# Three of the transposes of a Swin layer written as matmuls against the identity

## The chip, the cores and the metric

The kernel runs on 1 core of one Trainium2 chip. The metric is the device time of one execution in microseconds (us); the profiler's span, from the first to the last record, is a little shorter. Engines are named as in the profile: PE is TensorE's matmul, PEld its weight load, DVE VectorE, ACT ScalarE, POOL GpSimd, SP SyncE.

## The reference

Four layers follow one another on 48 channels. Only the first is touched by the change:

```python
# L0: x is (16, 48, 16, 16) -> 256 tokens of 48 channels per image, six Swin blocks
y = _ln(tokens, en_g, en_b)
for i in range(6):                                  # odd blocks are shifted by 4
    h = window_partition(roll(_ln(y, n1_g, n1_b)))  # 8x8 windows of 64 tokens
    q, k, v = (h @ qkvw.T + qkvb)                   # 6 heads of 8
    a = softmax(q * SCALE @ k.T + relative_bias (+ mask if shifted))
    y = y + roll_back(window_reverse((a @ v) @ pw.T + pb))
    y = y + gelu(_ln(y, n2_g, n2_b) @ f1w.T + f1b) @ f2w.T + f2b
y = _ln(y, fn_g, fn_b);  out = y + conv3x3(y)
```

Behind it come a layer of window mixing with sedenion-structured weights and an MLP, a dynamic depthwise convolution, and a gated scan with four directions. All data of the first layer is float32.

## The kernel before, in words

The kernel is written by hand, with one instruction stream per engine and semaphores between them. The order of each stream is fixed by the code; there is no planner.

The first layer treats the 16 images in 8 chunks of two, and six blocks: 48 slots (SLOTS), numbered n, with n % 8 the chunk and n // 8 the block. The blocks with odd number are shifted. The tokens of a chunk lie as 128 partitions x 4 tiles x 48 channels in `x_all`. A software pipeline over k runs through the slots: in pass k TensorE works on slot k (windows_T, project_qk, scores of the first half), k-1 (second half of the scores, attention, values_T), k-2 (proj, transpose_z, fc1) and k-3 (fc2). The order within a pass stands at L1575 to L1607:

bias and scores (second half) - proj - windows_T - fc2 - probs_T - project_v, project_qk - bias (first half) - transpose_z - probs_T (second half) - scores (first half) - values - fc1 - values_T.

Projections have channels on the partitions and the normalised tokens have tokens on the partitions, so TensorE turns the data round several times in each pass:

- windows_T(n), L1348 to L1364: two operations of 128x128 that turn `za`, the first normalised tokens, into `y_ps` (the PSUM bank named narrow). In a shifted block the second operand is a permutation, `perms[:, 0]`, in the others `ident`. ScalarE scales the result into `xa` (L1080), from which q, k and v are projected.
- probs_T(n, u), L1429 to L1438: six operations for each half, of the exponentials `d`.
- values_T(n), L1458 to L1473: two operations of 128x128 that turn `on`, the divided attention output. VectorE copies the result into `oT` (L651) for proj (L1483).
- transpose_z(n), L1487 to L1496: two operations on `zb`, the second normalised tokens.
- final_T(c), L1534 to L1543: two operations for each of the 8 chunks on `zf`, the last normalised tokens, against the permutation `perms[:, 1]`; ScalarE and VectorE write the result into the padded image `ypad` (L1130, L719), from which the 3x3 convolution (L1552) reads. final_T runs in passes 48, 49 and behind the pipeline.

VectorE's order in a pass (L743 to L805) is: reciprocal `rd` and the division into `on` (L632, L642), `oT`, `za`, the residual sums, the maxima of the scores `mx` (L613), the differences `d` (L626), `zb`, `v`, `k`, the squares, the maxima of the first half (L613 on scores_a) and their difference. Work that only some passes have stands at the end: tables and centring of weights for the next block, and in the last block the statistics of the final norm (L700, L704, L710) and the signs of the next layer's weights (L790).

Of the kernel before, what the change touches and what calls it, by code (L numbers as in the profile page):

```python
# [19 lines left out]
FIN_BANK, CONV_BANK, BACK_BANK = (0, 1, 2, 3, 2, 3, 2, 3), (0, 1, 4, 5), (6, 2, 7, 3)  # L20
# [56 lines left out]
def build(nc, x_tok, wpack, rpb_raw, mask_in, ident_in, ident2_in, en_in, fn_in,  # L77
          conv_in, sed_in, sign_in, l1_in, l2_in,
          front_in, taps_in, gates_in, l3_in, spread_in, out):
    with ExitStack() as ctx:  # L80

        def sb(name, shape, dt=F32):
            return ctx.enter_context(nc.sbuf_tensor(name, shape, dt))
# [10 lines left out]
        def l0(name, shape, dt=F32):  # L94
            return l0_memory.enter_context(nc.sbuf_tensor(name, shape, dt))
# [13 lines left out]
        ident = sb("ident", [128, 128])  # L109
# [27 lines left out]
        perms = l0("perms", [128, 2, 128])  # L137
# [10 lines left out]
        for s in range(2):  # L148
            t = Step()
# [111 lines left out]
        def live(n):  # L261
            return 0 <= n < SLOTS

        def shifted(n):
            return n // CHUNKS % 2 == 1
# [20 lines left out]
        B8 = [t[:, i, :] for t in (*sc_bank, hid_bank, y_bank, z_bank) for i in range(t.shape[1])]  # L286
# [7 lines left out]
        def tokens_of(e, h):  # L294
            return slice(128 * (2 * e + h), 128 * (2 * e + h) + 128)
# [1051 lines left out]
        def _(pe):  # L1347
            def windows_T(n):  # L1348


                if not live(n):
                    return
                t = st[n % 2]
                pe.wait_ge(z1_ready, n + 1)
                if n >= 2:
                    pe.wait_ge(x1_ready, n - 1)
                cols = y_ps[:, 0:256].rearrange("p (v b k) -> p b v k", v=2, b=2)
                for b in range(2):
                    z = t.za[:, 2 * b:2 * b + 2, :].rearrange("p u c -> p (u c)")
                    if shifted(n):  # L1360
                        op = pe.transpose(cols[:, b], z, perms[:, 0])
                    else:
                        op = pe.transpose(cols[:, b].rearrange("p v (y i) -> p y v i", y=2), z, ident[:])
                op.then_inc(pe_wT, 1)  # L1364

            def project_qk(n):
# [91 lines left out]
            def values_T(n):  # L1458

                if not live(n):  # L1460
                    return
                t = st[n % 2]
                pe.wait_ge(on_ready, n + 1)
                cols = y_ps[:, 0:256].rearrange("p (k x i) -> p k x i", k=4, x=4)
                for v in range(2):
                    if not shifted(n):
                        dst = cols[:, :, 2 * v:2 * v + 2].rearrange("p k x i -> p k (x i)")
                    elif v == 0:
                        dst = cols[:, :, 1:3].rearrange("p k x i -> p k (x i)")
                    else:  # L1470
                        dst = cols[:, :, 0:4:3]
                    op = pe.transpose(dst, t.on[:, 2 * v:2 * v + 2, :].rearrange("p u c -> p (u c)"), ident[:])
                op.then_inc(pe_oT, 1)  # L1473

            def proj(n):
# [58 lines left out]
            def final_T(c):  # L1534

                pe.wait_ge(zf_ready, c + 1)
                if c >= 4:
                    pe.wait_ge(y_act, c - 1)
                    pe.wait_ge(y_dve, c - 1)
                for b in range(2):  # L1540
                    z = zf[:, c % 4, 2 * b:2 * b + 2, :].rearrange("p u c -> p (u c)")
                    op = pe.transpose(B8[FIN_BANK[c]][:, 128 * b:128 * b + 128], z, perms[:, 1])
                op.then_inc(pe_fin, 1)  # L1543

            def conv(e, kys=(0, 2)):
# [29 lines left out]
            for k in range(SLOTS + 3):  # L1575
                bias(k - 1, 1)
                proj(k - 2)
                scores(k - 1, 1)
                windows_T(k)
                if k == 50:  # L1580
                    conv(0, (2,))
# [16 lines left out]
                if k == 48:  # L1598
                    final_T(0)
                    final_T(1)  # L1600
                values_T(k - 1)
                if k == 48:
                    final_T(2)
                    final_T(3)
# [15 lines left out]
            for e in range(4):  # L1620
                bank = B8[CONV_BANK[e]]
                pe.wait_ge(norm_ready, e + 1)
                for h in range(2):
                    pe.transpose(bank[:, 128 * h:128 * h + 128], z1[:, e, h, 0:128], ident[:])
                    for r in range(2):
                        op = pe.matmul(bank[64 * r:64 * r + 64, 256 + 64 * h:320 + 64 * h].rearrange("p (y x) -> p y x", x=4),
                                       z1[:, e, h, 128:192], later[:, :, r], start=True, stop=True)
# [3 lines left out]
            for m in range(6):  # L1631
                for a in range(6):
                    first = 768 * a + 128 * m
                    op = pe.matmul(B8[m // 2][:, 256 * (m % 2):256 * (m % 2) + 256], sed_w[:, first:first + 128], xs[:, a, :],
                                   start=(a == 0), stop=(a == 5))
# [3 lines left out]
            for e in range(4):  # L1639
                dst = B8[4 + e][:, 0:8 * C].rearrange("p (i h c) -> p i h c", h=2, c=C)  # L1640
                for h in range(2):
                    for j in range(2):
                        op = pe.matmul(dst[:, 2 * j:2 * j + 2, h], hs[:, j, tokens_of(e, h)], l1w[0:96, V_PROJ + 96 * j:V_PROJ + 96 * j + 96],
                                       start=True, stop=True)
# [44 lines left out]
            for tap in range(4):  # L1689
                op = pe.matmul(B8[5][0:112, 8 * tap:8 * tap + 8], l2w[0:64, U_W2 + 112 * tap:U_W2 + 112 * (tap + 1)], t2[:],  # L1690
                               start=True, stop=True)
# [398 lines left out]
```

## Time and profile before

| | |
|---|---|
| median of 3 runs | 987.27 us (987.24 to 991.51) |
| the profiled execution | 987.27 us, span 985.4 us, mean granted clock 0.865 |
| PE busy | 796.8 us (81%), 7978 records |
| PEld busy | 535.5 us (54%), 7980 records |
| DVE busy | 794.4 us (81%) |
| ACT busy | 574.2 us (58%) |
| POOL busy | 244.6 us (25%) |

The page's busy line, in 40 equal slices of some 24.6 us (a digit is tenths of busy time; PEclk tenths of the full clock):

```profile
PE   3799999999999999999999979798667655543544
DVE  8788889988888998888999965744459998989842
PEclk8699999999999999999999998799768765565656
```

The first layer lasts from the start to about 612 us, the first 25 digits. In the rows of a later section a matmul record has a duration that includes its way through the array, so that records following one another overlap in time: the rate at which they go through is read from the starts of neighbouring groups, the mean duration isn't that rate. The form "128*128 128x96" means weights of 128 rows and 128 columns and a moving operand of 128 partitions and 96 columns. "x4" is the number of records merged into one row. A bracket at the end of a row tells how long the engine sat idle before it, and which instruction ended that.

### The profile page before, as it was taken

Reading aid. Unit: us, or ns where it says so; the run is one execution under the profiler, and the core shown is the slowest. Engines: PE = TensorE matmul, PEld = TensorE weight load, DVE = VectorE, ACT = ScalarE, POOL = GpSimd, SP = SyncE. Lnnn points to the kernel's source line nnn. Section 1 sums busy time; section 2 is a strip of 40 time slices with the busy share of each in tenths; the row PEclk is TensorE's granted clock in tenths of the full one; section 3 lists DMA queues with packets and bytes.
Section 4 is the critical chain, followed back from the end, with each engine's and each line's share of the span. In section 5 each row is a group of like instructions: output and inputs, shape, how many; then the busy total and the mean of one; then the engine's idle time right before and its main releaser. Section 6 shows DMA issues by size and latency. Waiting matters only on the chain.

```text
span 985.4 us, 20394 instructions
## 1 busy us (share of the span) xinstructions
PE 796.8 (81%) x7978; PEld 535.5 (54%) x7980; DVE 794.4 (81%) x2001; ACT 574.2 (58%) x859; POOL 244.6 (25%) x272
## 2 busy tenths in 40 slices
PE   3799999999999999999999979798667655543544
PEld 1577877877777777777777764483111111121222
DVE  8788889988888998888999965744459998989842
ACT  2277777677777777777766663214667636555002
POOL 6122222222222222222222211571201221124100
PEclk8699999999999999999999998799768765565656
DMA  8200000000000000002000000100005666556300
GB/s 225 65 1 3 1 2 2 2 1 3 1 2 2 2 2 1 3 1 103 1 3 2 1 2 4 46 1 0 2 0 97 129 128 126 95 100 128 80 0 17
DMA packets 11621, 34.13 MB, mean 35 GB/s; under 512 B 1879, under 2 KB 4359, under 8 KB 11271
## 3 DMA queue, kind: packets, MB, share of 16 engines
q0 software_dynamic: 5904, 21.24, 11.4%
q1 hardware_dynamic: 5623, 11.60, 4.0%
q8 instruction: 64, 1.05, 0.4%
q14 instruction: 30, 0.25, 0.1%
HBM read 10.81 MB, written 0.79 MB: 12 GB/s over the span
## 4 chain that ended last, share of the span: by engine, by line
PE 62%; DVE 22%; issue 5%; ACT 5%; POOL 2%; DMA 2%; POOLq 0%; SPq 0%; DVEq 0%; ACTq 0%
PE narrow L1453 5%; PE wide L1376 4%; PE scores_a L1425 4%; PE scores_b L1425 4%; PE last L1530 4%; PE scores_a L1412 3%; PE scores_b L1436 3%; PE scores_b L1412 3%; PE scores_a L1436 3%; PE narrow L1483 3%; DVE prod L991 3%; DVE prod L999 2%; PE last L1526 2%; PE wide L1516 2%; PE last L1503 2%
## 5 line engine op out<-in xcount | busy, mean ns | idle before, releaser
L376 POOL TENSOR_TENSOR stb<-stb,neg_half 128x4 f32<-128x4 f32 x48 | 48.4, 1007 | 253.2 <-DVE stb L679 253.2
L1104 ACT ACTIVATE d<-d 128x768 f32<-128x768 f32 x96 | 80.6, 839 | 18.4 <-DVE d L626 17.9
L1453 PEld LDWEIGHTS narrow<-v,pt 128*64 128x64 f32 x2304 | 78.7, 137 | 13.4 <-issue 13.4
L1453 PE MATMUL narrow<-v,pt 128*64 128x54 f32 x2304 | 84.9, 224 | 0.1
L371 POOL TENSOR_TENSOR sta<-sta,neg_half 128x4 f32<-128x4 f32 x48 | 48.9, 1018 | 104.8 <-DVE sta L566 104.8
L1111 ACT ACTIVATE pt<-scores_a 128x768 f32<-128x768 f32 x48 | 38.9, 810 | 56.6 <-PE scores_a L1436 56.6
L1120 ACT ACT_TABLE_LOAD x47 | 60.3, 1283 | 0.8
L1104 ACT ACT_TABLE_LOAD x46 | 59.0, 1283 | 0.8
L613 DVE TENSOR_REDUCE mx<-scores_a 128x12 f32<-128x768 f32 x48 | 46.0, 958 | 16.7 <-PE scores_a L1425 16.7
L1700 PE MATMUL scores_b<-xb,gates_w 128*32 128x512 bf16 x192 | 25.7, 543 | 40.4 <-DVE yo L1013 31.7
L1120 ACT ACTIVATE ga<-wide 128x512 f32<-128x512 f32 x48 | 28.7, 598 | 48.2 <-PE wide L1516 48.2
L607 DVE COPY v<-narrow 64x96 f32<-64x96 f32 x192 | 48.9, 255 | 8.6 <-PE narrow L1388 6.6
L1530 PE MATMUL last<-wts,ga 128*128 128x48 f32 x384 | 55.5, 268 | 0.0
L626 DVE TENSOR_TENSOR d<-scores_a,mx 128x384 f32<-128x384 f32 x96 | 53.0, 553 | 1.7
L1376 PE MATMUL wide<-xa,wts 113*120 113x256 f32 x192 | 53.1, 401 | 0.8 <-ACT xa L1080 0.8
L1530 PEld LDWEIGHTS last<-wts,ga 128*128 128x128 f32 x384 | 51.5, 195 | 0.0
L626 DVE TENSOR_TENSOR d<-scores_b,mx 128x384 f32<-128x384 f32 x96 | 49.1, 553 | 1.7
L471 POOL DMA_DIRECT2D gsum<-mag x28 | 25.3, 903 | 100.9 <-ACT gate L1241 72.7
L594 DVE TENSOR_TENSOR k<-wide,fn_gb 120x768 f32<-120x768 f32 x48 | 46.0, 958 | 2.7 <-PE wide L1376 1.3
L613 DVE TENSOR_REDUCE mx<-scores_b 128x12 f32<-128x768 f32 x48 | 45.7, 953 | 1.1 <-PE scores_b L1425 0.4
L991 DVE TENSOR_TENSOR prod<-gate,hst 128x288 f32<-128x288 f32 x112 | 46.0, 451 | 0.3
L1425 PE MATMUL scores_a<-k,q 24*64 24x192 f32 x768 | 42.2, 334 | 1.4 <-DVE k L594 1.4
(330 smaller groups left out, 2168.2 us busy)
## 6 DMA issues: line engine op xcount, KB each, us to landing
gsum<-mag POOLq DMA_DIRECT2D x14, 512.0 KB, 4.6
ysum<-yo POOLq DMA_DIRECT2D x7, 768.0 KB, 5.8
ysum<-xd POOLq DMA_DIRECT2D x6, 768.0 KB, 5.8
gsum<-mag POOLq DMA_DIRECT2D x14, 256.0 KB, 4.7
wts<-in_wpack SPq DMA_DIRECT2D x6, 442.0 KB, 7.6
sed_w<-in_sed_in SPq DMA_DIRECT2D x1, 2304.0 KB, 8.0
graw<-in_gates_in SPq DMA_DIRECT2D x1, 1152.0 KB, 5.1
x_all<-in_x_tok SPq DMA_DIRECT2D x8, 96.0 KB, 2.9
```

Of the source, the lines that this page charges most:

```text
L371: pool.tensor_tensor(st[n % 2].sta[:, 1], st[n % 2].sta[:, 0], neg_half[:, 0:TILES], ALU.pow).then_inc(rstd1, 1)
L613: dve.tensor_reduce(st[n % 2].mx[:, u], sc_bank[u][:, :, 0:SC].rearrange("p r (g m) -> p r g m", m=N), AX.X, ALU.max).then_inc(mx_ready[u], 1)
L626: dve.tensor_tensor(t.d[:, u::2, 3 * r:3 * r + 3, :], s, mx, ALU.subtract).then_inc(d_ready[u], 1)
L991: dve.tensor_tensor(prod[:, n], gates, neighbours(x - 1), ALU.mult).then_inc(dve_step, 1)
L1104: act.activation(d, d, ACT.Exp).then_inc(p_ready[u], 1)
L1120: act.activation(t.g1[:], hid_bank[:, :, 0:256], ACT.Gelu).then_inc(g1_made, 1)
L1376: op = pe.matmul(hid_bank[0:120, part, 0:256], w[0:WIN, col:col + 120], t.xa[0:WIN, :], start=True, stop=True)
L1412: pe.matmul(dst, ident2[:], rhs, start=(part == 0), stop=(part == 1))
L1425: op = pe.matmul(sc_bank[u][64 * b:64 * b + 64, r, 192 * v:192 * v + 192], t.q[rows, cols], t.k[rows, :, cols], start=False, stop=True, sk ...
L1436: op = pe.transpose(sc_bank[u][:, v, 128 * h:128 * (h + 1)], t.d[:, 2 * v + u, 2 * h:2 * h + 2].rearrange("p h m -> p (h m)"), ident[:])
L1453: op = pe.matmul(y_ps[64 * b:64 * b + 64, q * VO:(q + 1) * VO], t.pt[:, q, h, 64 * b:64 * b + 64], t.v[:, q, b, h * VO:(h + 1) * VO], star ...
L1530: op = pe.matmul(z_ps[:, col:col + C], t.g1[:, u, 128 * b:128 * b + 128], w[:, W_2A:W_2A + C], start=False, stop=True, skip_group_check=True)
```

## The change

In windows_T, values_T and final_T the call of `pe.transpose(out, data, identity_or_permutation)` becomes `pe.matmul(out, data, identity_or_permutation, start=True, stop=True)`, with the same three operands. The other transposes of the kernel (probs_T, transpose_z, back and those of the later layers) stay as they are. Order, semaphores, buffers and the other engines' code are the same.

```diff
@@ windows_T @@
                     if shifted(n):
-                        op = pe.transpose(cols[:, b], z, perms[:, 0])
+                        op = pe.matmul(cols[:, b], z, perms[:, 0], start=True, stop=True)
                     else:
-                        op = pe.transpose(cols[:, b].rearrange("p v (y i) -> p y v i", y=2), z, ident[:])
+                        op = pe.matmul(cols[:, b].rearrange("p v (y i) -> p y v i", y=2), z, ident[:], start=True, stop=True)
                 op.then_inc(pe_wT, 1)
@@ values_T @@
-                    op = pe.transpose(dst, t.on[:, 2 * v:2 * v + 2, :].rearrange("p u c -> p (u c)"), ident[:])
+                    op = pe.matmul(dst, t.on[:, 2 * v:2 * v + 2, :].rearrange("p u c -> p (u c)"), ident[:], start=True, stop=True)
                 op.then_inc(pe_oT, 1)
@@ final_T @@
-                    op = pe.transpose(B8[FIN_BANK[c]][:, 128 * b:128 * b + 128], z, perms[:, 1])
+                    op = pe.matmul(B8[FIN_BANK[c]][:, 128 * b:128 * b + 128], z, perms[:, 1], start=True, stop=True)
                 op.then_inc(pe_fin, 1)
```

## Rows read from the trace of the kernel before

**Rows 1.** Windows: stretch, length, busy PE, PEld, DVE, ACT, POOL (records), clock, DMA, GB/s.
```profile
245.00:345.00 100.00, 97.74 (x1196) 77.27 (x1189) 87.61 (x204) 74.25 (x101) 22.87 (x26) 1.00 0.01 2
520.00:560.00 40.00, 37.21 (x478) 29.04 (x478) 37.23 (x91) 26.85 (x36) 11.90 (x13) 1.00 0.01 2
```

**Rows 2.** Waits, 45 to 445 us: who waited for whom, total us, times, longest.
```profile
DVE mx L613 <- PE scores_a L1425: 12.2, 35, 1.4
...
PEld narrow L1472 <- DVE on L642: 9.2, 14, 1.5
...
PE narrow L1472 <- DVE on L642: 4.4, 10, 1.1
```

**Rows 3.** Timeline of PE, one regular step: start, us, record, count.
```profile
295.07 0.38 PE L1472 MATMUL narrow<-ident,on 128*128 128x128 f32 x2
295.29 0.32 PE L1412 MATMUL scores_b<-bias_hm,ident 128*128 128x384 bf16 x1
...
297.40 0.44 PE L1361 MATMUL narrow<-perms,za 128*128 128x128 f32 x2
297.67 0.36 PE L1526 MATMUL last<-wts,gb 128*128 128x96 f32 x2
...
299.62 0.58 PE L1388 MATMUL narrow<-wts,xa 113*128 113x96 f32 x4
300.04 1.05 PE L1376 MATMUL wide<-xa,wts 113*120 113x256 f32 x4
300.93 0.33 PE L1412 MATMUL scores_a<-bias_hm,ident 128*128 128x384 bf16 x1
...
306.22 0.38 PE L1472 MATMUL narrow<-ident,on 128*128 128x128 f32 x2
```

**Rows 4.** Timeline of DVE in the same step.
```profile
303.49 0.96 DVE L613 TENSOR_REDUCE mx<-scores_a 128x12 f32<-128x768 f32 x1 [0.27 <-PE scores_a L1425]
```

**Rows 5.** Timelines of PE and DVE, a step of the sixth block.
```profile
549.63 0.44 PE L1472 MATMUL narrow<-ident,on 128*128 128x128 f32 x2 [0.92 <-DVE on L642]
...
558.24 0.96 DVE L613 TENSOR_REDUCE mx<-scores_a 128x12 f32<-128x768 f32 x1 [0.24 <-PE scores_a L1425]
...
562.05 0.44 PE L1472 MATMUL narrow<-ident,on 128*128 128x128 f32 x2 [0.91 <-DVE on L642]
```

**Rows 6.** Groups by form: busy us, mean ns of one | idle before, releaser.
```profile
L1526 PE MATMUL last<-wts,gb 128*128 128x96 f32 x192 | 38.5, 283 | 0.0
...
L1472 PE MATMUL narrow<-ident,on 128*128 128x128 f32 x96 | 20.1, 291 | 19.7 <-DVE on L642 19.7
```

**Rows 7.** Timeline of PE near 27 us, and windows at the layer's start and end.
```profile
26.28 1.95 PE L1376 MATMUL wide<-xa,wts 113*120 113x256 f32 x4
28.02 0.53 PE L1412 MATMUL scores_a<-bias_hm,ident 128*128 128x384 bf16 x1
...
25.00:30.00 5.00, 5.00 (x26) 3.71 (x24) 3.00 (x8) 2.48 (x4) 1.78 (x2) 0.59 1.00 280
...
40.00:45.00 5.00, 5.00 (x32) 3.57 (x31) 2.81 (x8) 1.26 (x2) 1.01 (x1) 0.50 0.00 0
45.00:50.00 5.00, 5.00 (x21) 3.82 (x20) 3.85 (x10) 2.14 (x5) 0.60 (x1) 0.54 0.00 2
...
590.00:595.00 5.00, 5.00 (x24) 4.23 (x24) 2.50 (x7) 1.13 (x2) 1.26 (x2) 0.50 0.00 0
```

**Rows 8.** The chain that ended last, pieces in order: start, us, what.
```profile
23.53 0.69 PE narrow L1363 x2
...
584.70 0.23 PE scores_a L1542 x2
...
589.27 0.69 PE narrow L1472 x2
589.96 0.85 PE scores_b L1542 x4
...
601.71 0.44 PE scores_b L1542 x4
...
611.66 0.38 PE scores_b L1542 x2
```

## The prediction, made before the changed kernel ran

> **What bounds the kernel now.** I read the busy shares of the page first, then the windows of the first layer, then who waited for whom, then one step record by record, and last the chain that ended last around the start and the end of that layer. The three edited functions run only in this first layer (to about 612 us of the 985.4), so nothing behind it can change but by a shift.
>
> In the layer's middle TensorE is busy 97.7 of 100 us at clock 1.00, VectorE 87.6 [rows 1]. Busy can hide waiting, so the waits come next: from 45 to 445 us (some 35 steps) TensorE sat idle for `on` only 4.4 us (its weight loads 9.2), while VectorE waited for the scores 12.2 us, in 35 cases of 35 [rows 2]. One regular step then decides it: from values_T (L1472) at 295.07 to the next at 306.22 are 11.15 us, filled record behind record [rows 3], and VectorE stands waiting for TensorE within it [rows 4]. Any TensorE time added in a regular step lengthens the step.
>
> Some steps are longer: in the sixth block values_T comes at 549.63 and at 562.05, 12.42 us apart, with 0.92 us of TensorE idle for `on` [rows 5]. That looks like room. The loop has to be followed round, though: values_T starts, TensorE runs without a gap through the scores, which end near 558.2; VectorE waits 0.24 us for just these (558.24) [rows 5] and then does its work until `on` is ready for the next values_T. Both values_T and windows_T lie between the start of that loop and the scores, so time added to them is not swallowed by the idle ahead of `on`: that idle lies in the part behind the scores, which holds neither. The same holds of the stalls at the block changes, where VectorE's extra work (tables, centring) also stands behind the scores.
>
> **The change, part by part.** All three edits are the same: a transpose becomes a float32 matmul with the same operands. It removes one MATMUL record and one weight load per operation and adds two of each: values_T now has 96 records for 96 operations (48 steps, two each), whereas the float32 matmul of L1526, also 96 operations, has 192 [rows 6]. No wait, no transfer and no buffer changes. 96 operations change in windows_T, 96 in values_T, 16 in final_T.
>
> Price of one now: values_T's pair takes from 295.07 to 295.29, 0.22 us, so 0.11 each [rows 3]; windows_T's pair 0.27 (297.40 to 297.67). Price of one after: no float32 matmul of 128 columns with 128x128 weights is to be seen in the layer, so it is bounded. By columns: L1376 puts four records of 256 columns through from 300.04 to 300.93, 0.22 us each [rows 3], so 0.11 for 128 columns and 0.22 for an operation. By weight loads: L1388 puts four records of only 96 columns through in 0.42 us (299.62 to 300.04), 0.105 each [rows 3], or 0.21 an operation. The two bounds nearly meet. I take 0.22, that is +0.11 an operation and +0.22 a pair. The low end is 0.20 an operation, +0.09; the far end is the busy time per operation, in which nothing of a load overlaps: 38.5 / 96 = 0.40 for L1526 against 20.1 / 96 = 0.21 for L1472 [rows 6], +0.19.
>
> At half clock the columns take twice that: L1376's four records start at 26.28 and the next group at 28.02, 0.435 us each [rows 7], so +0.22 an operation and +0.44 a pair.
>
> Which pairs lie on the path, and at what clock? windows_T(0) is off it: VectorE's embedding sets the end until 23.5 us, and TensorE idles meanwhile. From the chain: windows_T(1) at 23.53 is on it, then values_T(0) (39.7) and windows_T(2) (43.9), then values_T(47) at 589.27, all where the clock is near half; the first and the last of these four are shown [rows 8], and the clock beside them [rows 7]. windows_T(3) to (47), 45 pairs, and values_T(1) to (46), 46 pairs, are in the full loop. Of final_T the chain holds one pair at 584.70, two at 589.96 at half clock, two at 601.71 and one at 611.66 [rows 8]; the others are behind ypad writes of ScalarE and VectorE, which take some 1.1 us a chunk, and cost nothing unless those go.
>
> Sum: full clock 45 + 46 + 4 = 95 pairs x 0.22 = 20.9 us; half clock 4 + 2 = 6 pairs x 0.44 = 2.6 us; together 23.5. The profiled execution took 987.27 us (span 985.4), which is also the median of the three shown; 987.3 + 23.5 = 1010.8, so 1011. With the low price 95 x 0.18 + 6 x 0.36 = 19.3, 1006.5; with the far one 95 x 0.38 + 6 x 0.76 = 40.7, 1028.
>
> What is behind the lengthened operations: after values_T ScalarE and VectorE get `oT` 0.22 us later, but the four bias matmuls that TensorE does meanwhile (0.66 us) start later by as much, so proj waits no longer than before. After windows_T, ScalarE's `xa` is late by 0.22 us beside TensorE's own 0.22; between lie fc2 and six transposes. ScalarE waits for TensorE several times in each step and has room.
>
> **The rivals.**
> (a) The columns' price doesn't hold: the doubled weight loads of a full 128x128 stand in line instead of overlapping. For it: the means of single records are long and busy per operation is 0.40 [rows 6]. Against: L1388, with the same doubled loads, has 0.21 start to start [rows 3]. Time 1028.
> (b) The clock. TensorE's granted clock is near 0.5 in 25 to 30, 40 to 50 and 590 to 595 us, each time TensorE had been largely idle before [rows 7]. If matmuls in the place of transposes let it rise earlier or not fall, those stretches, some 25 us of TensorE time on the path (5.5 + 10 + 10), would shrink toward half: 12.5 us back, 1011 - 12.5 = 998. Against: the idle that precedes them is VectorE's work and stays, and at full clock in the loop the transposes do no visible harm: it reads 1.00 [rows 1] with 12 left per step anyhow. The Trainium skill (TensorE: Matmul & The Clock Gate, Part 4: PE-mode transpose) says that transposes don't count as activity in the way matmuls do, by which this rival would come in; the trace neither shows nor excludes it, as no stretch has transposes alone.
> (c) VectorE's longer steps swallow it after all: some 15 steps have a stall ahead of `on`. If half of each added 0.44 us went into them, 15 x 0.22 = 3.3 us would be missing, 1007.5.
> (d) Not slower: VectorE, not TensorE, sets the steps, and the records only look full. Place: the 91 loop pairs, worth 20.0 us, hidden; only the half-clock and final pairs would stay, 3.5 us, so 991, within 0.5%. It decides from the point where VectorE's step is longer than TensorE's plus 0.44. For it: VectorE is 37.2 of 40 us busy in the sixth block [rows 1]. Against: 87.6 of 100 in the regular part is 9.8 of 11.15 us, so 1.35 us of each step would have to be unseen work, and its waits for the scores [rows 2, 4] speak plainly.
> (e) The edit does not do what it says, since a matmul against the identity is built as the transpose it replaces: 987. Against: the two forms differ in record count for the same data type [rows 6].
>
> **How the numbers follow.** My forecast 0.75 (its own range 1006 to 1016, which takes in the low price and a few us of clock phase: the three runs shown differ by 4.3 us), (c) 0.08, (a) 0.07, (b) 0.06, (d) 0.03, (e) 0.01. The range 1004 to 1017 takes in (c) and leaves (a), (b), (d) and (e) out, 0.17 in all. About 0.5%, 4.9 us, is what a measurement of this kernel can tell from no change. Faster by that: 0.01, for no rival ends there. Within: (d) and (e), 0.03. Slower: 0.96.
>
> **What would show it.** L1361, L1363 and L1472 should have twice the records; the gap from values_T to the first bias matmul 0.43 to 0.46 us instead of 0.22, and from windows_T to fc2 0.47 to 0.50 instead of 0.27. The regular step should be 11.6 us instead of 11.15, and the last block's 12.85 instead of 12.42 with the stall ahead of `on` unchanged near 0.9 us; under (c) that stall is smaller. VectorE's wait for the scores should grow. Under (a) the regular step is 11.9 us. Under (b) the windows 25 to 30, 40 to 50 or 590 to 600 show a higher clock; and everything behind the first layer should take the same time as before. The prediction fails if the step length grows by less than 0.35 us or more than 0.55, or if the start or end of the layer moves by more than a few us on its own.

## The result

The changed kernel took 1014.0 us (median of 4 runs, 1012.63 to 1014.74) against 988.0 us (987.24 to 991.51) for the kernel before on the same chip: the ratio is 1.025, with a 95% interval of 1.0227 to 1.0273. It is slower by 26.0 us; 1011 (1004 to 1017) was forecast. The profiled execution took 1012.31 us, its span is 1010.4 us against 985.4.

The page's busy line of the changed kernel:

```profile
PE 826.8 (82%) x8186; PEld 565.8 (56%) x8188; DVE 796.4 (79%) x2001; ACT 573.6 (57%) x859; POOL 244.6 (24%) x272
```

One row of its windows (columns as in [rows 1]):

```profile
245.00:345.00 100.00, 98.02 (x1163) 79.02 (x1161) 83.42 (x194) 70.37 (x95) 21.91 (x25) 1.00 0.01 2
```

TensorE has 208 records more, one for each of the 208 operations, and 30 us more of busy time. The other engines do what they did. In the middle of the layer TensorE stays as full as before, and VectorE falls from 87.6 to 83.4 of 100 us [rows 1]: it waits longer for a slower TensorE. Not for the scores, though, as these waits from 45 to 445 us show (total, times, longest), the first of the kernel before and the other two of the changed one:

```profile
DVE oT L651 <- PE narrow L1472: 6.7, 21, 0.3
...
DVE oT L651 <- PE narrow L1472: 15.5, 33, 0.5
...
DVE mx L613 <- PE scores_a L1425: 11.3, 34, 1.0
```

Its wait for the scores is 11.3 us where it was 12.2 [rows 2]; what has grown is the wait for values_T's result, at the start of the loop.

The answer to [rows 3] is this regular step in the timeline of TensorE of the changed kernel:

```profile
316.61 0.61 PE L1472 MATMUL narrow<-ident,on 128*128 128x128 f32 x4
317.06 0.33 PE L1412 MATMUL scores_b<-bias_hm,ident 128*128 128x384 bf16 x1
...
319.16 0.71 PE L1361 MATMUL narrow<-perms,za 128*128 128x128 f32 x4
319.71 0.36 PE L1526 MATMUL last<-wts,gb 128*128 128x96 f32 x2
319.91 0.57 PE L1530 MATMUL last<-wts,ga 128*128 128x48 f32 x4
...
321.66 0.58 PE L1388 MATMUL narrow<-wts,xa 113*128 113x96 f32 x4
```

values_T now takes 0.45 us to the next group (317.06 - 316.61) instead of 0.22, windows_T 0.55 (319.71 - 319.16) instead of 0.27. What lies between has its old gaps: 2.10 us from the bias matmul to windows_T, where it was 2.11, and 1.95 from fc2 to L1388, as before. The starts of L1503 put the regular step at 11.65 us, where it was 11.15.

Of the long steps in the sixth block, answering to [rows 5], TensorE and then VectorE:

```profile
571.09 0.71 PE L1472 MATMUL narrow<-ident,on 128*128 128x128 f32 x4 [0.92 <-DVE on L642]
571.64 0.33 PE L1412 MATMUL scores_b<-bias_hm,ident 128*128 128x384 bf16 x1
...
580.25 0.96 DVE L613 TENSOR_REDUCE mx<-scores_a 128x12 f32<-128x768 f32 x1 [0.28 <-PE scores_a L1425]
...
584.06 0.71 PE L1472 MATMUL narrow<-ident,on 128*128 128x128 f32 x4 [0.92 <-DVE on L642]
```

The step is 12.97 us (584.06 - 571.09) instead of 12.42, and the idle ahead of `on` is 0.92 us as before. It swallowed nothing.

Where the 25.0 us between the two profiled spans lie, by four marks: the first fc1 on full weights (L1503), its 47th, the first copy of a finished map (L858), and the end.

| stretch | before | changed | difference |
|---|---|---|---|
| start to the first L1503 | 53.62 | 52.66 | -0.96 |
| first to 47th L1503, 46 steps | 530.38 | 554.18 | +23.80 |
| 47th L1503 to L858, the layer's end | 30.43 | 32.96 | +2.53 |
| L858 to the end, the later layers | 370.97 | 370.60 | -0.37 |

### The profile page after: what moved, and what is told of

The parts are those of the page before. It is cut to its first block, busy times and chain, and to the rows that moved or that the text cites. A ratio compares the mean times of both kernels' runs of the same rounds, so it can differ in the third digit from the quotient of the medians.

```text
span 1010.4 us, 20810 instructions
## 1 busy us (share of the span) xinstructions
PE 826.8 (82%) x8186; PEld 565.8 (56%) x8188; DVE 796.4 (79%) x2001; ACT 573.6 (57%) x859; POOL 244.6 (24%) x272
## 4 chain that ended last, share of the span: by engine, by line
PE 63%; DVE 22%; ACT 5%; issue 5%; POOL 2%; DMA 2%; POOLq 0%; SPq 0%; DVEq 0%; ACTq 0%
PE narrow L1453 5%; PE scores_a L1425 4%; PE wide L1376 4%; PE scores_b L1425 4%; PE last L1530 4%; PE scores_b L1412 3%; PE scores_a L1436 3%; PE scores_b L1436 3%; PE scores_a L1412 3%; PE narrow L1472 3%; PE narrow L1483 3%; DVE prod L991 3%; DVE prod L999 2%; PE last L1526 2%; PE wide L1516 2%
## 5 line engine op out<-in xcount | busy, mean ns | idle before, releaser
L1453 PEld LDWEIGHTS narrow<-v,pt 128*64 128x64 f32 x2304 | 78.7, 137 | 13.4 <-issue 13.4
L1453 PE MATMUL narrow<-v,pt 128*64 128x54 f32 x2304 | 84.9, 224 | 0.1
L371 POOL TENSOR_TENSOR sta<-sta,neg_half 128x4 f32<-128x4 f32 x48 | 48.8, 1017 | 115.7 <-DVE sta L566 115.7
L1080 ACT ACTIVATE xa<-narrow,wts 113x256 f32<-113x256 f32 x48 | 27.0, 564 | 52.6 <-PE narrow L1363 27.8
L1530 PE MATMUL last<-wts,ga 128*128 128x48 f32 x384 | 55.5, 268 | 0.0
L1700 PE MATMUL scores_b<-xb,gates_w 128*32 128x512 bf16 x192 | 26.2, 554 | 33.5 <-DVE yo L1013 24.8
L1376 PE MATMUL wide<-xa,wts 113*120 113x256 f32 x192 | 51.6, 392 | 0.8 <-ACT xa L1080 0.8
L1530 PEld LDWEIGHTS last<-wts,ga 128*128 128x128 f32 x384 | 51.5, 195 | 0.0
L1472 PE MATMUL narrow<-ident,on 128*128 128x128 f32 x192 | 32.6, 294 | 19.4 <-DVE on L642 19.4
```

What stands on the lines that cost most here:

```text
L1376: op = pe.matmul(hid_bank[0:120, part, 0:256], w[0:WIN, col:col + 120], t.xa[0:WIN, :], start=True, stop=True)
L1453: op = pe.matmul(y_ps[64 * b:64 * b + 64, q * VO:(q + 1) * VO], t.pt[:, q, h, 64 * b:64 * b + 64], t.v[:, q, b, h * VO:(h + 1) * VO], star ...
L1472: op = pe.matmul(dst, t.on[:, 2 * v:2 * v + 2, :].rearrange("p u c -> p (u c)"), ident[:], start=True, stop=True)
L1530: op = pe.matmul(z_ps[:, col:col + C], t.g1[:, u, 128 * b:128 * b + 128], w[:, W_2A:W_2A + C], start=False, stop=True, skip_group_check=True)
```

## The experiments

### Each edit alone

The three kernels each have one of the three edits of the change.

```diff
# windows_only: windows_T's pe.transpose -> pe.matmul(..., start=True, stop=True); the rest as before
# values_only:  the same in values_T alone
# final_only:   the same in final_T alone
```

> windows_T alone as matmuls (values_T and final_T stay transposes). Theory (each added record takes 0.11 us of TensorE on the path, and the first weight load of the pair, which is not covered behind the scores, is 0.06 us longer): 45 pairs x 0.28 = 12.6 us at full clock, plus some 1.0 at half clock: +13.6 us, about half of the whole; the pair goes from 0.27 to 0.55 us. Rival (the slower work is partly swallowed by VectorE's waits, and the three edits only add up to 25 together because they collide): clearly less than 12 us, or sums that don't add.

> values_T alone as matmuls. Theory: 46 pairs, of which some 28 follow the MLP matmuls directly and have their load covered (+0.22 to 0.23 us) and some 18 come after a stall for `on` (+0.28): 11.4 us, plus some 0.9 at half clock: +12.3 us. The stalls ahead of `on` keep their lengths (0.33, 1.2, 1.08 us beyond the regular gap). Rival (the steps with a stall swallow it): the stalls shrink by up to 0.22 us each and the total is about 8 us.

> final_T alone as matmuls, 16 operations. Theory: four pairs on the path at full clock x 0.22 and two at half clock x 0.44: +1.8 us, up to 2.5 with exposed loads. Rival (they hide behind ypad's writes): 0.

Measured, in us, each against 988.06 for the kernel before on the same chip:

| | median | ratio (95%) | 46 steps | layer's end | later layers |
|---|---|---|---|---|---|
| windows_only | 1004.52 | 1.0175 (1.015 to 1.0199) | +12.26 | +0.15 | +6.17 |
| values_only | 1002.30 | 1.0145 (1.0101 to 1.0189) | +12.72 | -2.83 | +2.45 |
| final_only | 990.90 | 1.0038 (1.0023 to 1.0053) | +1.33 | +2.12 | -0.03 |

By the medians the three add 33.5 us together, 7.5 more than the change does. In the loop they do add: over the first 45 steps windows_only has 12.25 us more than before, values_only 11.15, final_only 0, and the changed kernel 23.52, against a sum of 23.40; by the expectations it was to be 12.6 for the 45 pairs of windows_T and 11.4 for the 46 of values_T. The 1.3 to 1.6 us that values_only and final_only have beyond that lie in the 46th step alone, 12.7 and 12.5 us long instead of 11.15. There the granted clock fell: 0.73 from 590 to 595 us in values_only and 0.69 from 580 to 585 in final_only, where it is 1.00 in the 46th step before. The -2.83 us of values_only are mostly the clock as well, the other way: the first twelve matmuls of the convolution take 2.74 us there, and 5.23 before, in the stretch at half clock. The stalls of values_only keep their length: 0.92 us ahead of `on` in the sixth block, the step 12.69 us where 12.41 was. So the rival of swallowed work falls, and the misfit of the medians lies outside the loop, mostly behind the layer, where no edit is: the later layers took 377.1 us in windows_only and 371.0 before.

Where windows_only lost it shows in the timelines of TensorE, first of the kernel before:

```profile
657.52 2.02 PE L1643 MATMUL wide<-l1w,sed_h 96*128 96x96 f32 x16 [1.30 <-ACT sed_h L1207]
659.38 1.06 PE L1643 MATMUL narrow<-l1w,sed_h 96*128 96x96 f32 x8
...
664.91 0.65 PE L1658 MATMUL wide<-ident,z 128*112 128x128 f32 x4
```

and of windows_only:

```profile
667.24 2.38 PE L1643 MATMUL wide<-l1w,sed_h 96*128 96x96 f32 x16 [1.30 <-ACT sed_h L1207]
669.41 1.92 PE L1643 MATMUL narrow<-l1w,sed_h 96*128 96x96 f32 x8
...
679.54 0.65 PE L1658 MATMUL wide<-ident,z 128*112 128x128 f32 x4
```

Both come out of the same idle of 1.30 us. One needs 7.4 us from there to L1658 (664.91 - 657.52), the other 12.3 (679.54 - 667.24), as its records run at half the rate. The granted clock is 1.00 in a window of 20 us round this place before, 0.74 in windows_only.

### Does that short idle cost the clock

```diff
@@ windows_only @@
+            for _ in range(12):
+                pe.matmul(B8[3][:, 0:128], ident2[:], ident2[:], start=True, stop=True, skip_group_check=True)
             pe.wait_ge(h_ready, 6)
```

> windows_T alone as matmuls, with 12 unread matmuls (some 1.2 us) in the idle of 1.3 us ahead of the second layer's projection (L1643), in which that kernel's profiled execution lost the clock while the kernel before kept it. Theory (that loss, 3.9 us from L1643 to L1649, comes only of where in time the idle falls): the later layers take 373 us instead of 377, the whole some 1000.5 us instead of 1004.5. Rival (the layers behind are slower for another reason, such as the place of data or transfers): no change.

Measured: 999.95 us (999.7 to 1000.58), 4.6 less than windows_only. The idle ahead of L1643 is half as long, and the group runs at the rate of the kernel before:

```profile
667.92 2.03 PE L1645 MATMUL wide<-l1w,sed_h 96*128 96x96 f32 x16 [0.63 <-ACT sed_h L1207]
669.79 1.06 PE L1645 MATMUL narrow<-l1w,sed_h 96*128 96x96 f32 x8
```

The later layers took 371.7 us. A kernel that adds a dozen matmuls is 4.6 us faster, and the larger part of the 7.5 us that didn't add up was this. The group also starts 0.7 us later than in windows_only, so the runs show that the loss is gone with the filling, in all four of them (999.7 to 1000.58 us against 1003.85 to 1005.11), and not by itself that the shorter idle is what kept the clock.

### Twice as many records, but transposes

```diff
+                        for _ in range(2):
-                        op = pe.transpose(cols[:, b], z, perms[:, 0])
+                            op = pe.transpose(cols[:, b], z, perms[:, 0])
# the same in the unshifted branch of windows_T and in values_T; final_T as before
```

> windows_T and values_T issue each transpose twice, the second writing the same result over the first: as many records as the changed kernel, but all of them transposes. Theory (a record of 128 columns takes 0.11 us whichever its form; only an uncovered first load makes a difference, 0.14 against 0.19 us): pairs of 0.44 us behind covered loads and 0.49 behind uncovered ones, the regular step 11.6 us instead of 11.65, in all about 22 us over the kernel before, some 3 us under the changed one. Rival (the multiplying form itself is slower than the transposing form): per record less than 0.11 us, clearly under 18 us in all.

Measured: 1010.23 us (1007.7 to 1012.05), ratio 1.0231 (1.0205 to 1.0257), 22.2 us over before, as expected. A step in the timeline of TensorE:

```profile
314.52 0.60 PE L1475 MATMUL narrow<-ident,on 128*128 128x128 f32 x4
314.96 0.33 PE L1414 MATMUL scores_b<-bias_hm,ident 128*128 128x384 bf16 x1
...
317.06 0.66 PE L1362 MATMUL narrow<-perms,za 128*128 128x128 f32 x4
317.55 0.36 PE L1529 MATMUL last<-wts,gb 128*128 128x96 f32 x2
```

values_T 0.44, windows_T 0.49 us: four transposing records cost what four multiplying ones do, but for the first load of windows_T (0.49 against 0.55). The regular step is 11.58 to 11.59 us, against 11.65 in the changed kernel. Over the 45 steps twice_transposed has 538.80 us, 19.57 more than before, of the 23.52 that the change adds. So five sixths of the price are the number of records, which doubles; the other 3.95 us come with the multiplying form.

The run also bears on the clock at the start. The granted clock from 45 to 50 us was 0.54 before [rows 7], 0.77 in the changed kernel, 0.75 in windows_only, and 0.79 here, where windows_T and values_T are transposes; in values_only, with matmuls, it was 0.54. From 25 to 30 us it was 0.59 before, 0.82 in the changed kernel and 1.00 here. When the clock rises there doesn't follow the form. Nor does it follow the code at all: before_filled, described below, runs the code of the kernel before up to 31 us, and its clock from 25 to 30 us was 1.00. In this order, the changed kernel and then before_filled (columns as in [rows 1]):

```profile
25.00:30.00 5.00, 4.86 (x40) 4.00 (x38) 3.09 (x9) 3.90 (x6) 1.98 (x2) 0.82 0.83 261
45.00:50.00 5.00, 5.00 (x38) 4.30 (x40) 3.70 (x10) 3.36 (x6) 0.79 (x2) 0.77 0.01 2
...
25.00:30.00 5.00, 5.00 (x39) 3.96 (x37) 3.00 (x8) 3.24 (x5) 2.11 (x2) 1.00 0.83 246
```

### Columns or weight loads

windows_T in the changed kernel streams 64 columns in the place of 128 from slot 2 on; it leaves half of the turned tokens unwritten.

```diff
-op = pe.matmul(cols[:, b], z, perms[:, 0], start=True, stop=True)
+op = pe.matmul(cols[:, b] if n < 2 else cols[:, b, 0], z, perms[:, 0, 0:128 if n < 2 else 64], start=True, stop=True)
```

> The changed kernel, but windows_T's matmuls from the third slot on stream only 64 of the 128 columns, so half of the turned tokens is not written (the output is another one). Theory A (at 128 columns the streaming of columns sets the 0.11 us of a record, the weight loads could go faster): the pair shrinks by up to 0.22 us, 45 pairs, 10 us: some 1003 us. Theory B (a record with weights of 128x128 in float32 takes 0.105 to 0.11 us for its load, however few columns follow, as L1530 with 48 columns suggests): the pair stays within 0.03 us of the changed kernel's 0.55, and the time at 1012 to 1014 us.

Measured: 1015.33 us (1012.63 to 1017.47). The 45 steps sum to 542.60 us, those of the changed kernel to 542.75. The whole is a little above Theory B's 1012 to 1014 us; the 46th step alone is 12.80 us, where the changed kernel has 11.43. The timeline of TensorE:

```profile
320.19 0.66 PE L1361 MATMUL narrow<-perms,za 128*128 128x64 f32 x4
320.69 0.41 PE L1527 MATMUL last<-wts,gb 128*128 128x96 f32 x2
320.94 0.57 PE L1531 MATMUL last<-wts,ga 128*128 128x48 f32 x4
```

The pair starts the next group 0.05 us earlier, and that group gives it back (0.25 instead of 0.20). Theory B holds: with full float32 weights of 128x128 a record goes by in 0.10 to 0.11 us at 128 columns and at 64, and at 48 too, as the four records of L1531 show, which take 0.40 us to the next group (320.94 to 321.34). Down to 48 columns, fewer of them buy nothing. That the columns set the same limit at 128 is an estimate, half of the 0.22 us of L1376's 256 [rows 3]; no run separates the two there.

### Is windows_T's 0.55 us the place or the operation

```diff
@@ the changed kernel, order of a pass @@
-                windows_T(k)
                 if k == 50:
                     conv(0, (2,))
                 fc2(k - 3)
+                windows_T(k)
```

> The changed kernel with windows_T moved behind fc2, so that it follows full 128x128 matmuls instead of the small tiles of the scores. Theory (the longer pair of 0.55 us comes from a first weight load that isn't covered behind the scores, whoever comes first there): windows_T's pair 0.44 to 0.45 us as values_T's, and fc2's first record takes over the exposed load, so regular steps stay near 11.65 us; in shifted blocks the wait of 0.17 us ahead of windows_T goes, 11.79 becomes 11.65 or a little more if project_v now waits for xa: 1009 to 1014 us. Rival (the pair is longer because of its own operands, the permuted or strided output): it stays 0.55 us wherever it stands.

Measured: 1028.59 us (1024.09 to 1029.39), 39.9 over the kernel before on the same chip, where the changed kernel is 26.0 over; 1009 to 1014 was expected. The timeline of TensorE:

```profile
314.85 0.46 PE L1526 MATMUL last<-wts,gb 128*128 128x96 f32 x2
315.15 0.57 PE L1530 MATMUL last<-wts,ga 128*128 128x48 f32 x4
315.55 0.43 PE L1526 MATMUL last<-wts,gb 128*128 128x96 f32 x2
315.82 0.57 PE L1530 MATMUL last<-wts,ga 128*128 128x48 f32 x4
316.22 0.68 PE L1361 MATMUL narrow<-perms,za 128*128 128x128 f32 x4
316.74 0.82 PE L1436 MATMUL scores_a<-ident,d 128*128 128x128 f32 x6
317.61 0.69 PE L1388 MATMUL narrow<-wts,xa 113*128 113x96 f32 x4
```

and two of its waits from 45 to 445 us (total, times, longest):

```profile
DVE v L607 <- PE narrow L1388: 18.0, 32, 0.9
...
PEld narrow L1388 <- ACT xa L1080: 8.1, 33, 0.3
```

The first record behind the scores does bear an extra: fc2's first pair takes 0.30 us here and 0.20 in the changed kernel. But windows_T's pair is still 0.52, not 0.44, so the scores ahead explain only a part. It now follows the 48-column records of L1530, and fc2's own second pair, which does too, takes 0.27 us (315.55 to 315.82) instead of 0.20: an extra behind such records as well, though why was not tested. The time went elsewhere: six transposes alone stand between windows_T and project_v now, `xa` comes too late in all of some 33 steps, VectorE's `v` waits for that in turn, and the regular step is 11.95 us. I had named this wait and priced it at next to nothing; it cost 0.3 us a step and more where tables are made.

### All of probs_T as matmuls too

```diff
-op = pe.transpose(sc_bank[u][:, v, 128 * h:128 * (h + 1)], t.d[...], ident[:])
+op = pe.matmul(sc_bank[u][:, v, 128 * h:128 * (h + 1)], t.d[...], ident[:], start=True, stop=True)
```

> The changed kernel with the twelve transposes of probs_T in each slot as matmuls too. Theory (one more record, 0.11 us, for each operation, all on the path): probs_T's six operations go from 0.68 to 1.33 us and from 0.75 to 1.4 us, the step grows by 1.3 us, 48 slots, 62 us, a little more at half clock: 1075 to 1080 us. Rival (VectorE or ScalarE become a part of the loop, or the clock gains from more matmuls): clearly off that line, under 1065 us.

Measured: 1079.17 us (1076.71 to 1082.23), as expected. In TensorE's timeline the six operations are twelve records, 331.11 to 332.54 and 340.59 to 342.00:

```profile
331.11 1.50 PE L1436 MATMUL scores_b<-ident,d 128*128 128x128 f32 x12
332.54 0.88 PE L1425 MATMUL scores_a<-k,q 24*64 24x192 f32 x16
...
340.59 1.57 PE L1436 MATMUL scores_a<-ident,d 128*128 128x128 f32 x12
342.00 0.58 PE L1388 MATMUL narrow<-wts,xa 113*128 113x96 f32 x4
```

The regular step is 13.06 us, 1.41 more than in the changed kernel, 0.117 us for each of twelve operations. The line holds from 4 edited operations in a step to 16.

### Filling the idle ahead of values_T

```diff
+                if k in (1, 48):
+                    for _ in range(56 if k == 1 else 34):
+                        pe.matmul(B8[3][:, 0:256], ident2[:], bias_hm[:, 0:256], start=True, stop=True, skip_group_check=True)
                 values_T(k - 1)
# in the kernel before (before_filled) and in the changed kernel (after_filled)
```

> The kernel before, with idle time of TensorE filled by matmuls that nobody reads (into a PSUM bank that is free there): 56 of them in pass 1 ahead of values_T (some 6 us of the 7.1 us in which TensorE waits for VectorE) and 34 in pass 48 ahead of values_T (3.6 us of 4.1). Theory (TensorE's clock fell to half in these idle stretches, and the 10 us of TensorE work behind each, which lie on the path, then ran at half): both stretches run at the full clock, windows 40 to 50 and 590 to 595 read near 1.0 instead of 0.5, and 3 to 5 us go in each, 6 to 10 us in all: 978 to 982 us. Rival (the stretches behind are set by VectorE, whose work doesn't get faster): under 3 us. Third possibility: the later layers lose the clock in one of their own short idles at the new times and give some of it back.

> The same filling in the changed kernel. Theory (the change costs 23.5 us in the loop between the second and the next to last slot, and the rest of the 25 us lies in the half clock stretches at both ends): with the clock up at both ends the difference to the filled kernel before is 23.5 us in the loop plus about 1 us: some 1003 to 1008 us. Rival (the change costs the same at either clock): 25 to 26 us over the filled kernel before.

Measured against 987.75 us for the kernel before on the same chip: before_filled 982.5 us (978.68 to 984.63), ratio 0.9944 (0.9928 to 0.9959), faster than both kernels and just above the 978 to 982 expected; after_filled 1008.9 us (1005.86 to 1010.53), ratio 1.0208 (1.0194 to 1.0222). Windows of before_filled:

```profile
40.00:50.00 10.00, 9.57 (x121) 7.26 (x122) 8.39 (x20) 5.98 (x10) 2.62 (x3) 1.00 0.01 2
...
590.00:595.00 5.00, 4.33 (x24) 1.92 (x22) 4.70 (x12) 4.03 (x8) 1.17 (x2) 1.00 0.00 0
```

The clock is 1.00 where it was 0.50 and 0.54 [rows 7]. The first L1503 comes 4.45 us earlier (49.17), the layer's end takes 4.33 us less (26.10), the 46 steps are the same (530.39), and the later layers took 374.8 us instead of 371.0, so that 3.9 of the 8.8 us went back: the third possibility. Of the 4.45 us at the start 0.82 are not the filling's: L1453, the last group ahead of the first unread matmul, starts at 29.95 us instead of 30.77, as the clock happened to rise sooner. That leaves 8.0 us for the filling. Between the two filled kernels the spans differ by 23.5 us (1004.0 - 980.5): 0.70 at the start, 23.69 in the 46 steps, 1.34 at the layer's end, -2.2 in the later layers. By profile that is what was expected; by median it is 26.4 us, so the rival of "the same at either clock" isn't excluded by the times.

### A place without the wait

The kernel before, with windows_T in shifted blocks between the two halves of fc2.

```diff
                 for b in range(2):
+                    if b:
+                        windows_T(between)      # slot k where shifted, none otherwise; the call ahead of fc2 stays for the unshifted
                     pe.matmul(z_ps[:, 96 * b:96 * b + 96], t.g2[:, 128 * b:128 * b + 128], ...)
```

> The kernel before (transposes everywhere), with windows_T in the shifted blocks moved between the two halves of fc2. Theory: TensorE's wait of 0.17 us for the residual sum of the shifted blocks goes in 24 steps and nothing else becomes late, since ScalarE still gets its input 1.2 us ahead of project_v: shifted regular steps 11.29 becomes 11.13 to 11.2, in all 2 to 4 us less than before (984 to 986). Rival (xa comes too late for project_v, which waits for it): steps of 11.3 us and more, no gain or a loss.

Measured: 988.53 us (987.52 to 989.82), ratio 1.0004 (0.9995 to 1.0013): nothing. The timeline of TensorE in a shifted block:

```profile
192.25 0.88 PE L1425 MATMUL scores_b<-k,q 24*64 24x192 f32 x16
193.06 0.46 PE L1529 MATMUL last<-wts,gb 128*128 128x96 f32 x2
```

The 0.17 us ahead of windows_T are gone: 0.81 us from the scores to the next group (193.06 - 192.25), 0.98 before. But fc2's first pair now bears the extra behind the scores, 0.30 us where 0.20 was. Most shifted steps are 11.23 instead of 11.29, and the 45 steps 518.21 instead of 519.23; the later layers of the profiled execution took 3.9 us more. Neither `xa` nor anything else was late; the expected 2 to 4 us were wrong because the wait covered a cost that another group has to bear in its turn: of the 0.17 us a step, 0.06 came out.

## Why the prediction was right, and where it missed

**TensorE sets the steps, the long ones too.** Right. The loop followed from values_T over the scores to `on` forecast that the idle of 0.92 us ahead of `on` would stay, and it is 0.92 us; rivals (c) and (d) fall. values_only shows it with one edit. One sign named for it did not come: VectorE's wait for the scores was to grow, and went from 12.2 to 11.3 us. The added waiting is for values_T's result (6.7 to 15.5 us), which VectorE needs at the start of the same loop.

**Two records for one, +0.11 us an operation.** Right in kind, a little small in size. In values_T behind the MLP it is 0.45 - 0.22 = 0.23 us a pair, as forecast. In windows_T it is 0.55 - 0.27 = 0.28 a pair, and in values_T behind an idle the same: 571.64 - 571.09 = 0.55 us, where 549.63 to 549.90 was 0.27. I had left out that a weight load of the multiplying form is a longer one, which shows where the first of them has nothing to cover it: the groups of the two kernels have 144 and 196 ns for the mean of one. Before, and then in the changed kernel (columns as in [rows 6]):

```profile
L1472 PEld LDWEIGHTS narrow<-ident,on 128*128 128x128 f32 x96 | 11.7, 144 | 30.7 <-DVE on L642 28.4
```

```profile
L1472 PEld LDWEIGHTS narrow<-ident,on 128*128 128x128 f32 x192 | 27.8, 196 | 29.3 <-DVE on L642 28.1
```

With 45 pairs x 0.28, 28 x 0.23 and 18 x 0.28 the loop gets 24.1 us; 20.0 us were forecast and 23.8 measured. This is the term that was mis-sized. twice_transposed, with the shorter load, has 0.06 us less in windows_T's pair, and 0.06 to 0.12 less in a step. That this comes of the first load alone is read from these numbers and not separated by a run. Rival (a) falls, with a regular step of 11.65 us and not 11.9, and so does (e), with the records doubled.

**The cost at half clock.** The forecast had 1.3 us for three pairs at the start; measured was -0.96. The price was not what failed there: values_T(0) goes from 0.48 us to 1.02, in the kernel before and then in the changed one,

```profile
39.67 0.69 PE L1472 MATMUL narrow<-ident,on 128*128 128x128 f32 x2 [7.14 <-DVE on L642]
40.15 0.53 PE L1412 MATMUL scores_b<-bias_hm,ident 128*128 128x384 bf16 x1
...
38.95 1.22 PE L1472 MATMUL narrow<-ident,on 128*128 128x128 f32 x4 [7.12 <-DVE on L642]
39.97 0.53 PE L1412 MATMUL scores_b<-bias_hm,ident 128*128 128x384 bf16 x1
```

windows_T(2) from 0.48 to 1.01 and windows_T(1) from 0.61 to 1.02, 1.5 us in all, somewhat more than forecast. What the sum lacked is a clock that rose sooner, from 25 to 30 us and again from 45 to 50, and gave 2.4 us back. At the layer's end 2.2 us were forecast for final_T (four pairs at full clock, two at half, 1.8) and values_T(47) (0.44); measured was 2.5 (values_T(47) 0.53, the two half-clock pairs of final_T 0.43 each), and final_only had 2.1 there.

**The clock as rival (b).** Of the rival a part came: the window from 25 to 30 us rose from 0.59 to 0.82 and that from 45 to 50 us from 0.54 to 0.77, worth some 1.2 us each against the forecast. Its reason did not: twice_transposed has both rises without a single matmul more, and before_filled the first of them with the very code of the kernel before. In the stretch from 40 to 45 us and at the end of the layer the clock is 0.50 as before. The Trainium skill (TensorE: Matmul & The Clock Gate, Part 4: PE-mode transpose) says that transposes don't count as activity in the way matmuls do. By these runs, more matmuls in the place of transposes were not needed for the rise, and it stays open what weight either has, as each stretch also holds other matmuls.

**Everything behind the layer the same.** Right for this kernel (-0.37 us), by luck more than by reason: windows_only had +6.17 there. And 23.5 us against 25.0 in the spans hides two misses, 3.8 too little in the loop and 2.3 too much at the start; that they partly cancel is luck too. Without the second the time would have been some 1016 us, still within the forecast's range.

**The sum against the median.** The medians differ by 26.0 us, the profiled spans by 25.0. In the forecast's chances (d) and (e) add up to 0.04, not to the 0.03 given for no change; nothing hangs on it.

## What to carry to other kernels

Look at the number of records that an operation becomes before its arithmetic: a float32 transpose is one here, a float32 matmul two, and with full 128x128 weights each costs some 0.11 us at the full clock, down to 48 columns. Follow the loop round before calling an idle a reserve: time added between the idle's end and the work that it waits for comes out in full. And read the gain or loss of an edit from its own stretch, with the layers behind it set apart: here they moved by up to 6 us for the same code, and a stretch at the start by 0.8 us.

## What the runs showed of the hardware that was not expected

- TensorE's clock can be lost behind a short idle at one time and kept behind an equal one at another: after 1.30 us of idle ahead of L1643 the kernel before went on at full rate, while windows_only soon fell to half, for some 10 us. The same with 1.60 us ahead of L1494 in the 46th step: kept in the kernel before, lost in values_only. With the idle ahead of L1643 cut to 0.63 us it was kept. The layers behind the first took between 370.6 and 377.1 us in the kernels run, with the same code.
- Keeping TensorE busy with unread matmuls in two idles of 7.1 and 4.1 us, a row of work that costs nothing on the path, made the kernel before 0.56% faster (0.9944, 0.9928 to 0.9959), and some 8 us faster within the layer.
- Four transposing and four multiplying float32 records of 128x128 take 0.44 and 0.45 us where their loads are covered. Halving the columns of the latter to 64 didn't shorten the regular step of 11.65 us.
